# Wide attention: scores by query and their maxima ahead of scores by key and their addition

### What does this kernel compute?

```python
Q = split_heads(input_Q @ W_Q)
K = split_heads(input_K @ W_K)
V = split_heads(input_V @ W_V)
scores = jnp.einsum('bhsd,bhtd->bhst', Q, K) / np.sqrt(D_K)
attn = jax.nn.softmax(scores, axis=-1)
value = jnp.einsum('bhst,bhtd->bhsd', attn, V)
value = value.transpose(0, 2, 1, 3).reshape(b, s, HEADS * D_K)
return value @ W_O
```

### What does the change do?

In each step TensorE computes the scores by query of the pair two ahead before the scores by key of the present pair, and VectorE takes the maxima before it does the addition. No instruction is added or removed, and the programs of ScalarE and GpSimd stay as they are.

```diff
                 def pair(n):
                     last, before, following, far = on(n, -1), on(n, -2), on(n, 1), on(n, AHEAD)
                     for s in range(QT):
-                        scores_T(n, s)
                         if on(n, 2) is not None:
                             scores(on(n, 2), s)
+                        scores_T(n, s)
                         if s:
                             attend(n, s - 1)
...
                     for s in range(QT):
-                        shift(n, s)
                         if on(n, 2) is not None:
                             take_max(on(n, 2), s)
+                        shift(n, s)
                         if s == 0 and following is not None:
                             split_max(uses(n, "turn"))
```

### What does the profiler show before the change?

One profiled execution on the slowest core, in us unless ns is written; L12 is line 12 of the kernel. 1 busy time (PEld: TensorE's weight loads), 2 busy tenths in 40 slices (PEclk: granted clock), 3 DMA queues, 4 the chain that ended last, 5 costly groups with the idle time before them and its releaser, 6 DMA issues. The chain is left out here.

```text
span 6262.8 us, 85834 instructions
## 1 busy us (share of the span) xinstructions
PE 4873.2 (78%) x26576; PEld 2478.2 (40%) x26588; DVE 3649.4 (58%) x7125; ACT 2149.0 (34%) x3809; POOL 1948.4 (31%) x1730
## 2 busy tenths in 40 slices
PE   5888888864948998459999999976599958888323
PEld 3555555533733333234444444433233323444112
DVE  3877777861026665655666666665567745555602
ACT  2222222221325555233333333330365633444000
POOL 2666666643231110003334334330211101110044
PEclk7989899987978999779999999998799988999666
DMA  4333333322632221000000000000222212221035
GB/s 132 88 85 86 85 85 85 84 64 100 198 97 74 67 62 36 14 27 1 1 0 0 0 0 0 0 6 0 57 70 62 65 37 59 63 65 37 1 103 125
DMA packets 267557, 348.13 MB, mean 56 GB/s; under 512 B 109048, under 2 KB 192122, under 8 KB 262204
## 3 DMA queue, kind: packets, MB, share of 16 engines
q1 hardware_dynamic: 226620, 250.92, 14.6%
q0 software_dynamic: 40704, 94.24, 5.4%
HBM read 252.99 MB, written 90.70 MB: 55 GB/s over the span
## 5 line engine op out<-in xcount | busy, mean ns | idle before, releaser
L2658 DVE TENSOR_REDUCE neg_max<-ps_scores 128x1 f32<-128x512 f32 (+3 forms) x1536 | 916.5, 621 | 575.7 <-PE ps_scores L2304 313.3
L2528 ACT ACTIVATE exps<-ps_scores_T 128x512 f32<-128x512 f32 (+3 forms) x1536 | 797.9, 543 | 867.6 <-PE ps_scores_T L2319 502.6
L1519 POOL DMA_INDIRECT gathered<-kv_table,row_index x768 | 794.8, 1035 | 505.2 <-DVE sampled L1932 230.1
L2304 PE MATMUL ps_scores<-k_stack,q_stack 96*128 96x512 bf16 (+4 forms) x1536 | 570.9, 373 | 115.4 <-DVE neg_max L2658 88.8
L1712 PE MATMUL ps_picked<-ctx_T,kv_parts 128*64 128x512 bf16 x5376 | 613.7, 383 | 11.1 <-DVE ctx_T L1909 6.0
L699 DVE TENSOR_TENSOR exps<-ps_scores_T,max_spread 128x1024 f32<-128x1024 f32 x256 | 313.2, 1223 | 505.9 <-PE ps_scores_T L479 440.3
L2319 PE MATMUL ps_scores_T<-q_stack,k_stack 98*128 98x512 bf16 (+4 forms) x1536 | 555.0, 363 | 53.7 <-DMA q_stack<-max_parts 26.1
L1909 DVE TENSOR_SCALAR ctx_T<-index_all,key_numbers 128x1024 bf16<-128x1024 f16 x896 | 382.3, 489 | 199.3 <-PE ps_picked L1712 153.9
L619 ACT ACTIVATE exps<-exps 128x1024 f32<-128x1024 f32 x256 | 270.5, 1057 | 448.2 <-DVE exps L699 448.2
L1712 PEld LDWEIGHTS ps_picked<-ctx_T,kv_parts 128*64 128x64 bf16 x5376 | 294.4, 111 | 310.1 <-issue 45.0
L406 POOL TENSOR_TENSOR total<-total,exps 128x1024 f32<-128x1024 f32 x128 | 300.8, 2350 | 297.7 <-ACT exps L619 297.6
(11 more groups left out here) (451 smaller groups left out, 8096.5 us busy)
## 6 DMA issues: line engine op xcount, KB each, us to landing
index_all<-index_rows SPq DMA_DIRECT2D x224, 256.0 KB, 3.2
q_parts_dram<-q_parts SPq DMA_DIRECT2D x144, 128.0 KB
k_parts_dram<-k_parts SPq DMA_DIRECT2D x144, 128.0 KB
q_stack<-q_parts_dram SPq DMA_DIRECT2D x96, 192.0 KB
k_stack<-k_parts_dram SPq DMA_DIRECT2D x96, 192.0 KB
kv_table<-kv_rows SPq DMA_DIRECT2D x128, 128.0 KB
gathered<-kv_table,row_index POOLq DMA_INDIRECT x768, 2.6
q_stack<-q_parts_dram SPq DMA_DIRECT2D x96, 128.0 KB
```

The lines of the kernel that those rows point to most:

```text
L1519: nc.gpsimd.indirect_dma_start(got[x][:, t, n - pen[hp], h, :], None, table[u][hp // 2], bass.IndirectOffsetOnAxis(ap=row_idx[u][:, t, hp, ...
L2304: ins = nc.tensor.matmul(ps_s[u % 2][:, :keys(t)], stack["q"][c][:MAX_ROW, hh, t * P:(t + 1) * P], stack["k"][c][:MAX_ROW, hh, :keys(t)], ...
L2528: nc.scalar.activation(exps[i % 2][:, h, q0:], ps_t[u % 2][:, q0:], ACT.Exp).then_inc(exp_done, 1)
L2658: nc.vector.tensor_reduce(neg_max[ahead[1] % 2][:, u:u + 1], ps_s[u % 2][:, :keys(t)], AX_X, ALU.max, negate=True).then_inc(maxed, 1)
```

### How fast was the old version?

| what | value |
| --- | --- |
| median of 3 runs | 6255.08 us |
| the profiled execution: time, span | 6264.61 us, 6262.8 us |
| granted TensorE clock, mean over the span | 0.888 |
| busy: TensorE, VectorE, ScalarE, GpSimd | 78%, 58%, 34%, 31% |
| first to last start of the scores by key (line 479) | 2822.6 to 4169.7 us |

### What happened to the run time?

Slower: a run takes 1.9% more time than it did.

The changed kernel takes 6380.7 us (median of 4 runs, 6368.96 to 6390.1) against 6258.44 us for the kernel before in the same comparison (4 runs): a ratio of 1.0193, with a 95% interval of 1.0171 to 1.0214, so 1.93% or 121 us slower.

The account below looks back on a forecast made before the run. The prediction took TensorE to bound the wide attention stage: 1.14 us in the first step plus 1.0 in the second, 2.14 us for some 62 pairs, 133 us added to 6255 gives 6388 us, between 6320 and 6420 in 8 of 10 cases.

Parts of the forecast that it names:

- TensorE bounds the stage, and what makes it wait is added to the end: Wide attention stage: TensorE busy 395.69 of 400 us at clock 1.00; its waits add to the end, freeing other engines gives nothing.
- The copy of the raw heads and the second spread copy wait behind the exponential, in ScalarE's program order: First and second step of a pair: ScalarE makes these copies, which TensorE needs, only after the exponential; 1.14 and about 1.0 us.
- The third and fourth step lose nothing: Last two steps of a pair: needed copies precede the exponential, the values product comes a step later; no cost.
- Swapped, the addition comes one maximum later, 1.14 us, all of it TensorE idle time: First step of a pair: VectorE's addition starts at 3423.34 instead of 3422.20; the whole 1.14 us becomes TensorE idle time.
- About 1.0 us in the second step: Second step: the spread copy delays q's projection, which overwrites the bank it reads; hardly any slack, so about 1.0 us.
- The sum, 62 x 2.14 = 133 us, 6388 us: Whole stage: 1.14 + 1.0 = 2.14 us for each of some 62 pairs, 133 us on top of 6255 us.
- the first step's term: First step of each pair: 1.14 us of TensorE idle time, part of the 2.14 us per pair.
- A lower clock in the new gaps: TensorE's new gaps: a lower granted clock there would add to the 133 us; no size given.
- The other side: Copies are not TensorE's real wait; earlier maxima free score banks: 62 x 0.24 = 15 us less, 6240 us; chance of faster 0.04.
- The small wait: First step, before the sums: TensorE already waited 0.24 us for the raw heads' copy in the kernel before.

### Why was the prediction right, and where it was off?

The cause of the measured 1.93%: on ScalarE two copies that TensorE needs, of the raw heads in the first step of a pair and of the second half of the spread maxima in the second step, stand behind that step's exponential. Until such a copy has read its PSUM bank, TensorE's next product into that bank waits. The change lets the exponential begin about 1 us later, mainly because the scores by key, which its chain starts from, come one product (0.96 us) later on TensorE. So TensorE, which is the bound of the stage, waits longer, and each first step grows by 0.86 us and each second step by 1.05 us; 63 x 1.91 = 120 us. With these two copies moved ahead of the exponential and the change kept, the kernel took 0.9974 times the time of before, with the exponential no earlier than in the change.

- *TensorE bounds the stage, and what makes it wait is added to the end.* Right: it was busy 395.69 of 400 us before and 367.62 after, and the lengthening of its steps sums to 120 of the measured 121 us.
- *The copy of the raw heads and the second spread copy wait behind the exponential, in ScalarE's program order.* Right, shown by moving each alone ahead of the exponential in the changed kernel: with the raw copy ahead it took 1.0077 times the time before, with the spread copy ahead 1.0076, against 1.0193 with neither, and each edit shortened its own step only. The Trainium skill says in "PSUM — Partial Sum Buffer", section "Engine vs sequencer instructions", that ScalarE's queue is strictly first in, first out. The changed kernel's trace agrees: the product that fills the raw heads ended at 3424.67 + 1.08 = 3425.75 and the copy began only at 3427.28, as the exponential ended (3426.32 + 1.06 = 3427.38).
- *The third and fourth step lose nothing.* Right: 4.84 and 4.91 us before and after, although the addition is later there too (3438.58 - 3436.26 = 2.32 us into a third step, before 3433.62 - 3432.35 = 1.27 us).
- *Swapped, the addition comes one maximum later, 1.14 us, all of it TensorE idle time.* This is the step that failed in its reason, and its size was off by a quarter. With VectorE's order put back, and only the two products swapped, 99 of the 121 us remained: the addition waits for scores that come one product later, and the maximum mostly hides under that product. That the forecast came out near all the same is partly luck: one product later (0.96 us) and one maximum later (1.14 us) happen to be about the same delay. The size: in the first step the maximum begins 1.18 us into the step, while the addition that it displaces had begun 1.44 us in. So the addition moved by 1.18 + 1.14 - 1.44 = 0.88 us, and the step grew by 0.86 us, not 1.14. Why the addition had begun so late in this step, 0.31 us behind the modelled end of its product, was not tested.
- *About 1.0 us in the second step.* Measured 1.05 us: the addition moved from 1.23 to 2.37 us into the step, 1.14 us, and 0.09 us of that did not reach TensorE. Without the maximum ahead of it the addition moved to 2.09 us, so here too most of the delay is the later product.
- *The sum, 62 x 2.14 = 133 us, 6388 us.* Measured 63 x 1.91 = 120 us and 6380.7 us; the first step's term, 0.86 instead of 1.14 us, makes most of the difference. A lower clock in the new gaps, which would have added to it, did not come: the granted clock stayed at 1.00 from 3100 to 3900 us.
- *The other side: the copies are not what TensorE waits for, and 0.24 us a pair goes.* It fell: the copies are what it waits for. The small wait did exist, though: with both copies ahead of the exponential the first step is 0.13 us shorter than in the kernel before, and TensorE's recorded wait for the raw copy goes from 43 times to 5 between 2850 and 4150 us.

### What carries over to other kernels?

Where an engine at its bound is fed by a helper engine with a fixed order, look at what stands ahead of each of the helper's releases: moving up work that "has time" can delay a long instruction, and with it a short copy that is queued behind it and has none. Of two swaps on two engines, don't cost each by itself: an operation begins at the later of its data and its turn, so the swap of the score products on TensorE alone cost 99 us, the swap of maximum and addition on VectorE alone 283 us, and both together 121 us. The Trainium skill's "Perfetto Trace Analysis", section "Optimization Strategy", says that the same gap repeating on the engine that should be saturated can mean too few buffers for the next tile. Both gaps here are of that shape, 56 times each between 2850 and 4150 us of the changed kernel, and each is a wait for a bank to be read; but no buffer was added to close them, the reader's order did it.

### What did the runs show of the hardware that was not expected?

With the maximum ahead of the addition on VectorE, and TensorE's order as in the kernel before, a gap of 1.98 us on TensorE, in a stage that is otherwise dense, was followed by a fall of the granted clock from 1.00 to a mean of 0.64 over 3435.20 to 3439.90 us, with a product at about half speed (2.02 against 1.02 us). The clock fell behind the gap and the sums that followed; it was 0.50 from 3436.00 to 3438.80 and 1.00 again from 3439.20. The 0.50 is the lower of the clock's two levels, 1.2 GHz against 2.4 GHz, the states that the Trainium skill names in "TensorE: Matmul & The Clock Gate", section "What's actually happening". Such a gap does not always bring the fall: first steps of the same length (7.24 us) were followed by second steps at a clock of 1.00 and by others at a mean of 0.82 to 0.86, and what decides between them these runs do not show. The second step was 8.90 us long on the mean against about 8.0 us without a fall, so by estimate the clock took about 63 x 0.9 = 57 us there. In the change itself, with its shorter gaps, the clock stayed at 1.00 from 3100 to 3900 us.
